# Moving the output rows of a pipelined graph-attention kernel to a stage one turn later on ScalarE

**Trace summary.** How to read it: one execution, slowest core, us unless ns; L and a number is a source line. 1 busy time by engine, 2 the same in 40 slices (tenths; PEclk the granted TensorE clock), 3 DMA queues, 4 the chain that set the end, 5 groups by cost and what they waited for, 6 DMA issues and landing times.

```text
span 1155.4 us, 27130 instructions
## 1 busy us (share of the span) xinstructions
PE 1096.5 (95%) x9688; PEld 1017.0 (88%) x9688; DVE 908.4 (79%) x2735; ACT 889.1 (77%) x2733; POOL 387.1 (34%) x496
## 2 busy tenths in 40 slices
PE   6889999999999999999999999999999999999874
PEld 5778999999999999999999999999999999999763
DVE  2557788888888888888888888888888888888753
ACT  4457778878887887888788788877877887788654
POOL 1333234232333433233343333334323233342321
PEclk9999999999999999999999999999999999999987
DMA  8000010000000000000000000000000000000000
GB/s 266 20 19 20 1 29 29 29 1 29 28 27 27 27 27 4 23 27 27 27 27 27 12 15 27 27 27 27 27 23 4 27 27 27 27 18 20 10 11 18
DMA packets 27874, 32.34 MB, mean 28 GB/s; under 512 B 2694, under 2 KB 23434, under 8 KB 27578
## 3 DMA queue, kind: packets, MB, share of 16 engines
q1 hardware_dynamic: 27184, 31.47, 8.8%
q10 hardware_dynamic: 650, 0.34, 0.1%
HBM read 23.41 MB, written 8.39 MB: 28 GB/s over the span
## 4 chain that ended last, share of the span: by engine, by line
PE 42%; DVE 38%; issue 7%; ACT 7%; POOL 5%; DMA 0%; DVEq 0%; POOLq 0%; ACTq 0%
PE b L383 17%; PE d L560 7%; DVE d L978 5%; PE d L383 5%; DVE stats L935 3%; PE b L646 3%; PE b L625 3%; DVE add_p L965 3%; DVE qk_max L978 3%; DVE qk_p L1013 3%; POOL rstd L858 2%; DVE add_p L1032 2%; DVE gat_gp_low L996 2%; DVE add_max L968 2%; ACT out_s L770 2%
## 5 line engine op out<-in xcount | busy, mean ns | idle before, releaser
L708 ACT ACTIVATE qk_p<-d,qk_max 128x128 f32<-128x128 f32 x512 | 179.3, 411 | 3.4 <-DVE qk_max L978 3.4
L879 POOL TENSOR_TENSOR h_res<-h_res,b_r 128x256 f32<-128x256 f32 x64 | 46.8, 752 | 305.2 <-ACT h_res L699 305.2
L383 PE MATMUL b<-wo_w_high,gat_gp_high 128*128 128x258 f32 x512 | 145.0, 283 | 2.5 <-DVE add_p L965 2.5
L856 POOL TENSOR_TENSOR vare<-mv,eps 128x2 f32<-128x2 f32 x96 | 62.2, 648 | 252.3 <-DVE mv L942 252.3
L383 PE MATMUL b<-wo_w_high,gat_gp_low 128*128 128x258 f32 x512 | 144.2, 282 | 0.0
L383 PE MATMUL b<-wo_w_low,gat_gp_high 128*128 128x258 f32 x512 | 144.1, 282 | 0.0
L718 ACT ACTIVATE wh<-d 128x1024 f32<-128x1024 f32 x64 | 65.7, 1027 | 93.1 <-PE d L383 93.1
L904 POOL TENSOR_TENSOR gat_gp_low<-gat_g,gat_gp_high 128x1024 fp32r<-128x1024 f32 x32 | 77.1, 2409 | 170.9 <-ACT gat_gp_high L803 170.9
L978 DVE CUSTOM_DVE_ANT_0 d<-d,mask 128x128 f32<-128x128 f32 x512 | 130.5, 331 | 2.0 <-issue 2.0
L560 PE MATMUL d<-add_pt,wh 128*128 128x128 f32 x1024 | 128.0, 278 | 3.2 <-ACT wh L718 3.2
L708 ACT ACTIVATION_READ_ACCUMULATOR qk_p<-d,qk_max 128x1 f32 x512 | 128.8, 252 | 0.0
(11 more groups left out here) (182 smaller groups left out, 3574.5 us busy)
## 6 DMA issues: line engine op xcount, KB each, us to landing
x_in<-in_xT SPq DMA_DIRECT2D x32, 256.0 KB, 3.1
x_res<-in_x SPq DMA_DIRECT2D x32, 256.0 KB, 3.2
out_x<-out_s SPq DMA_DIRECT2D x32, 256.0 KB, 2.2
gat_g<-in_W_headsT SPq DMA_DIRECT2D x1, 1024.0 KB, 5.2
wh<-in_W_heads SPq DMA_DIRECT2D x2, 512.0 KB, 7.9
qk_p<-in_W_outT SPq DMA_DIRECT2D x1, 1024.0 KB, 10.8
shared<-in_W_out SPq DMA_DIRECT2D x1, 1024.0 KB, 13.2
qk_pt<-in_w SPq DMA_DIRECT2D x2, 256.0 KB, 8.9
```

Of the source, the lines that this page charges most:

```text
L383: mm = pe.matmul(dst, lhs[a][k], rhs[b][k], start=(k == 0 and i == 0), stop=(k == n - 1 and i == 2))
L708: a = act.activation(qk_p[:, r, ob, b, :], at(f"qk_scores_{half}")[:, j * P:(j + 1) * P], ACT.Exp, bias=mx[:, j:j + 1], scale=-1.0, accum_ ...
L856: pool.tensor_tensor(vare[:], var, eps[:], ALU.add).then_inc(vare_ready, 1)
L879: p = pool.tensor_tensor(h_res[:, b], h_res[:, b], b2_r[:], ALU.add)
```

**Old kernel.**

- measured, median of 3 runs: 1159.28 us (1158.08 to 1159.53)
- profiled execution, its own time: 1157.43 us
- its span: 1155.4 us
- mean granted TensorE clock: 0.988
- TensorE matmul busy: 1096.5 us (95%)
- VectorE (DVE) busy: 908.4 us (79%)
- ScalarE (ACT) busy: 889.1 us (77%)
- GpSimd (POOL) busy: 387.1 us (34%)
- TensorE / DVE / ACT / POOL busy in the turn from 558.50 to 592.02 us: 33.38 / 28.03 / 27.38 / 11.69 of 33.52 us
- ACT idle ahead of the output rows, ended by POOL's shift: 39.6 us in 31 times
- DVE idle ahead of the low part of transposed x1, ended by ACT's copy: 65.9 us in 32 times
- ACT idle ahead of the exponentials of the additive scores, ended by DVE's maximum: 34.3 us in 32 times

**Task.**

```python
# L0_gnn_ref: two layers of graph attention (4 heads, then 1), feed-forward, layer norm
e = f1[:, :, :, None] + f2[:, :, None, :]              # additive scores
e = jnp.where(e > 0, e, LEAKY_ALPHA * e)
...
x = _layernorm(x + _L0_gnn_ref(x, adj, ...), axis=-1)  # x1 in the kernel
...
# L1_gnn_ref: 8 heads, masked softmax of q k, output projection
scores = jnp.einsum('bhqd,bhkd->bhqk', q, k) * scale
...
x = _layernorm(x + _L1_gnn_ref(x, adj, ...), axis=-1)  # y2, then the output rows
```

**Patch.** Output rows become stage O with a lag of 6, one turn behind E. ACT writes them directly behind the slopes of the additive scores (stage A), ahead of the exponentials; the store on SyncE follows stage O. POOL's part stays in stage E, with its wait for the output rows of the group before. The drain at the end has one turn more.

```diff
-LAGS = {"X": 0, "A": 1, "B": 2, "D": 3, "C": 4, "E": 5}
+LAGS = {"X": 0, "A": 1, "B": 2, "D": 3, "C": 4, "E": 5, "O": 6}
...
-            for i in range(NG, NG + LAGS["E"]):
+            for i in range(NG, NG + LAGS["O"]):
                 one(Count(i))
...
-                if "E" in live:
-                    par = g["E"].base % 2
-                    sp.wait_ge(act_done["out_ready"], g["E"].plus(1).value())
-                    sp.dma_start(out_groups[:, g["E"].value()], out_s[:, par]).then_inc(stored[par], 16)
+                if "O" in live:
+                    par = g["O"].base % 2
+                    sp.wait_ge(act_done["out_ready"], g["O"].plus(1).value())
+                    sp.dma_start(out_groups[:, g["O"].value()], out_s[:, par]).then_inc(stored[par], 16)
...
                 if A:
...
                         act.activation(flat(add_p[:, 2 * hp:2 * hp + 2], "h b m"), at(f"add_scores_{hp}")[:], ACT.Copy,
                                        scale=SLOPE).then_inc(act_done[f"slope_{hp}"], 1)
+                if O:
+                    par = g["O"].base % 2
+                    act.wait_ge(pool_done["shift2_ready"], n_o)
+                    if g["O"].base >= 2:
+                        act.wait_ge(stored[par], g["O"].half().times(16).value())
+                    for b in range(G):
+                        a = act.activation(out_s[:, par, b], y2[:, par, b], ACT.Identity, bias=shift2[:, b:b + 1],
+                                           scale=rstd2[:, b:b + 1])
+                    a.then_inc(act_done["out_ready"], 1)
...
-                if E:
-                    par = g["E"].base % 2
-                    act.wait_ge(pool_done["shift2_ready"], n_e)
-                    if g["E"].base >= 2:
-                        act.wait_ge(stored[par], g["E"].half().times(16).value())
-                    for b in range(G):
-                        a = act.activation(out_s[:, par, b], y2[:, par, b], ACT.Identity, bias=shift2[:, b:b + 1],
-                                           scale=rstd2[:, b:b + 1])
-                    a.then_inc(act_done["out_ready"], 1)
                 if D:
                     act.wait_ge(pe_done["x1_t_done"], n_d)
                     act.activation(x1_t[0][:].rearrange("p k b n -> p (k b n)"), at("x1_t")[:], ACT.Copy)\
```

More of the change, by code:

```diff
@@ L664, in body @@
             def body(g, live, it):
-                X, A, B, D, C, E = [stage in live for stage in "XABDCE"]
-                n_x, n_a, n_b, n_d, n_c, n_e = [g[stage].plus(1).value() for stage in "XABDCE"]
+                X, A, B, D, C, O = [stage in live for stage in "XABDCO"]
+                n_x, n_a, n_b, n_d, n_c, n_o = [g[stage].plus(1).value() for stage in "XABDCO"]
                 if it.first(3):
```

**Predicted.** TensorE was taken to bound the steady state, busy 33.38 of 33.52 us a turn. Gains of 6.2 us (27 turns) and 1 us (last turns) gave 1159.3 - 7.2 = 1152.1 us; range 1147.5 to 1157.

**Effect.** Faster: a run takes 0.69% less time than it did.

The changed kernel takes 1150.33 us (1149.90 to 1150.38) against 1159.25 us for the kernel before: ratio 0.9931, 95% interval 0.9918 to 0.9944, 8.9 us faster. The forecast was 1152 us (1147.5 to 1157), faster. The profiled executions are 1149.9 and 1157.43 us, their spans 1147.7 and 1155.4 us.

A forecast was written before the change was run, and what follows sets the result against it.

The forecast's parts named there:

- the stall sits at q: At the q product: q starts 1.73 us after the x1 transposes end, 1.50 without rows ahead; gain 0.23 us a turn.
- wait and work together: ACT ahead of the x1 copy: 1.03 us wait for POOL's shift plus 1.10 us of output rows delay it to 594.75.
- the 1.10 us behind the slopes: ACT behind the slopes: added rows fill an idle hole of 1.10 us before DVE's maximum, counted as 0.
- The rival: Behind the slopes: hole shorter than rows, TensorE waits 0.3 us in 28 turns, 1168 us; slower had chance 0.05.
- The steady turns: At q: 27 turns counted at 0.23 us each, 6.2 us gained.
- The last turns: End of the kernel, where output rows stand in the chain too: 1 us gained.

**Why the prediction was right, and where its sizes were off.**

**The main cause.** Giving the output rows the data of the turn before takes a repeated stall of about 0.2 us out of TensorE's stream, at the q product. In the kernel before, ACT finished the copy of v, sat idle 1.03 us until POOL had the shift of the same turn, wrote rows for 1.10 us, and so reached the copy of transposed x1 at 594.75 when the transposes had ended at 594.48. q started 2.33 us after the first transpose. Now it starts after 2.11 us, and a turn takes 33.33 us in place of 33.52.

**That the stall sits at q, and that 1.50 us from the end of the transposes to q is what remains: right.** The prediction read 1.73 us in a steady turn and 1.50 us in a late turn where the rows were not in the way. The changed kernel has 593.53 - (591.42 + 0.60) = 1.51 us. TensorE then shows no idle time: 33.32 us of matmul in a turn of 33.32 us. The Trainium skill, "Perfetto Trace Analysis", § Identifying the Most-Contended Engine, warns that matmul busy share is no measure of how near the engine is to its roofline. This trace agrees: before, TensorE was recorded busy for 33.38 of 33.52 us, which leaves 0.14 us idle, and a turn still gave back 0.19 us, since the recorded busy time shrank as well. The full size of the stall shows in the spacing of matmul starts.

**What exactly made ACT late: wait and work together.** The prediction named both (the rows stand ahead of the copy "after waiting 1.03 us for POOL's shift") and did not separate them. Three runs did. With the rows in their old place but of the turn before, so that nothing is waited for, the kernel took 1149.27 us (ratio 0.9932): the lag alone gives the whole gain, and the new place adds nothing on balance (it costs 0.02 us in each turn and saves 0.6 us at the end, see below). With rows cut from 256 to 8 columns in the old place and turn, wait included, it took 1149.89 us (0.9930): the wait alone does no harm. With the rows of the same turn put behind the copy of x1, q was freed as well, yet the kernel took 1178.64 us (1.0182), since TensorE then idled 0.86 us ahead of the product with v (mha_t), whose copy of probabilities the rows had pushed back. Rows that start when v's copy ends, or that take 0.68 us, finish before the transposes do; rows that start with the shift and run 1.1 us do not.

**That the 1.10 us behind the slopes cost 0: right but for about 0.02 us a turn.** ACT had 1.10 us of idle time there until DVE's maximum; with the rows in it, slopes to first exponential stayed at 2.18 us. Rows cut to 8 columns there, one turn late as in the changed kernel, gave a turn of 33.30 us against 33.33.

**The rival, that the rows overfill this hole and slow the kernel to 1168 us: it did not happen.** It would have needed 0.3 us of stall in a turn. Even with the rows written twice there, TensorE lost only 0.08 us a turn and the kernel took 1154.16 us, still under the kernel before (0.9966).

**The terms of the sum.** The steady turns were put at 27 times 0.23 = 6.2 us; they gave 5.2 us, because the turn shrank by 0.19 us and not by 0.23. The first turns with rows had a smaller stall (q at 2.24 us), the last of the 27 had none, and of the 0.22 us gained at q some 0.02 us comes back elsewhere in the turn. With rows one turn late in the old place, or of 8 columns in either place, a turn is 33.30 us, so this 0.02 us is the price of the full rows behind the slopes.

The last turns were put at 1 us, without a number from the trace behind it; the profiles differ by 2.3 us there, and that is the term that missed. About half of it is due to the rows, the rest to the moment at which TensorE's clock dropped. It falls into three parts.

The first part is 0.84 us, in the turn that ends with the thirty-first q. From the x1 transposes to that q it took 2.99 us before and 2.13 us after, but it took 2.87 us with short rows as well, in the old place and turn or behind the slopes one turn later. The busy times of these stretches (stretch, length, busy us of PE, PEld, DVE, ACT, POOL, granted clock) say why; the first is the kernel before, the second the changed one, the third the one with short rows in the old place:

```profile
1092.23:1095.22 2.99, 2.97 (x14) 2.53 (x15) 1.00 (x3) 2.09 (x5) 2.91 (x7) 0.55 0.13 45
```

```profile
1086.86:1088.99 2.13, 1.73 (x14) 1.51 (x15) 1.01 (x3) 1.47 (x4) 2.05 (x6) 1.00 0.00 0
```

```profile
1084.72:1087.59 2.87, 2.87 (x15) 2.81 (x15) 1.26 (x3) 1.69 (x5) 2.79 (x7) 0.50 0.24 85
```

The granted clock was at its lower level of 1.2 GHz in all of the third and most of the first, and at 2.4 GHz in the second. The whole turn had nearly as much of the lower clock in both kernels (mean granted clock 0.95 before and 0.94 after, TensorE busy 25.14 of 29.80 us and 25.11 of 28.96 us); it only fell elsewhere in the turn. So of the 0.86 us in this stretch about 0.1 us (2.99 - 2.87) is due to the rows and about 0.7 us to the clock.

The second part is 0.46 us, in the turn that ends with the last q. The same stretch went from 2.99 to 2.59 us there, at a granted clock of 0.52 and 0.50, and 2.59 or 2.60 us it is in every kernel here where full rows behind the shift of the same turn do not stand ahead of the copy of x1, except for 2.36 us, at a clock of 0.56, with the rows written twice; so 0.4 us there is due to the rows.

The third part is 1.0 us behind the last q. Here the rows in the old place stand ahead of ACT's copy of the last qk probabilities, and the product with v (L625) waits for that copy. First the kernel before, then the changed one:

```profile
1141.11 1.08 ACT L770 ACTIVATE out_s<-shared,shift,rstd 128x256 f32<-128x256 f32 x2
1142.09 1.01 ACT L739 ACTIVATE qk_pt<-d 128x1024 f32<-128x1024 f32 x1
```

```profile
1133.89 0.60 ACT L771 ACTIVATE v_s<-b 128x512 f32<-128x512 f32 x1 [1.41 <-PE b L383]
1134.77 1.02 ACT L748 ACTIVATE qk_pt<-d 128x1024 f32<-128x1024 f32 x1 [0.28 <-PE d L534]
```

The copy starts 1142.09 - 1122.68 = 19.41 us behind the last q before, and 1134.77 - 1115.99 = 18.78 us behind it in the changed kernel: 0.6 us. With the rows one turn late but in the old place it is 19.41 us again, so this gain comes from the new place and not from the lag. The other 0.4 us go with the clock: from the start of DVE's low part of mha_t to its next layer-norm statistics it took 3.91 us at a mean granted clock of 0.74 before, 3.49 us at 0.86 in the changed kernel, and 3.94 us at 0.74 with the rows one turn late in the old place.

So the rows gave 0.1 + 0.4 + 0.6 = 1.1 us of the last turns, close to the 1 us of the forecast, and the clock the other 1.1 us. That the sum of 7.2 us came so near to the 7.7 us between the profiled spans is partly luck: the steady turns were put 1.0 us too high, and the clock, which the prediction left out, gave 1.1 us.

The 8.9 us between the medians are 1.2 us more than the 7.7 us between the profiled spans. The profiled execution of the kernel before lies 1.8 us under its median, that of the changed kernel 0.4 us under its own; single executions of one kernel differ by 0.5 to 4.6 us in these runs, so this part carries no cause.

**What to carry to other kernels.**

When an engine's queue holds an item that nobody waits for in this turn, ask first what it waits for itself: giving it last turn's data lets it run in idle time that is already there, and its place may then matter little, as it did here. Moving such an item within the same turn can free one consumer and starve the next, as the 1.8% loss behind the copy of x1 shows. On an engine that is recorded busy for 99.6% of a turn (33.38 of 33.52 us) the stalls are read from the spacing of instruction starts at the consumers, and the size of the gain from a turn in which the suspect is not in the way.

**What the hardware showed beyond that.**

Cutting an activation from 256 to 8 columns saved little: 592 ns became 380 ns, and the pair went from 1.10 to 0.68 us, so the second started about 0.3 us behind the first. So about two thirds of the length of the activation with 256 columns, with its own scale and bias per partition, is a fixed cost here. The Trainium skill, "Perfetto Trace Analysis", § Optimizing Scalar/DVE Operations, gives about 93 ns of data-access overhead per instruction for ScalarE on SBUF, and about twice that as profiled latency. The trace agrees that there is a fixed cost; what is left at 8 columns, 0.3 us from start to start, is more than that overhead.

The chain of waits changed its face entirely for a stall of 0.2 us: DVE had 38% of it before and 4% after, with the same DVE work (908.4 and 908.8 us busy). The likely reason, argued and not tested, is that two paths of nearly equal length stood side by side: the chain's shares told which was longer, not by how much.
